# Mixture-of-experts kernel: routed rows gathered by token and added into token sums, with the router worked out between shared units

## The chip, the cores and the metric

One Trainium2 chip, one of its cores. The metric is the device time of one execution in microseconds (us). The times of a kernel are the median of its timed executions; a profiled execution gives the trace, with its own time.

## The reference

The input has 8 sequences of 1024 tokens of width 256, in float32. Two blocks follow each other, each with a residual and a layer norm without learned scale:

```python
x = _layernorm(x + attention(x))          # 16 heads of width 16, softmax over 1024 keys
x = _layernorm(x + ffn(x))

def ffn(x):                               # T = 8192 tokens, 8 experts, inner width 352
    probs = softmax(x @ gate_w.T)
    topk_w, topk_i = top_k(probs, 2)
    topk_w = topk_w / sum(topk_w)
    out = sum over the two experts of topk_w * (silu(x @ w_gate[e]) * (x @ w_up[e])) @ w_down[e]
    sg = sigmoid(x @ shared_gate_w.T)
    return out + sg * (silu(x @ sw_gate) * (x @ sw_up)) @ sw_down
```

## The kernel before

Attention runs first, for 128 pairs of sequence and head; it leaves its context in HBM. On SP's queue it also stores zeros: 136 tiles of 128 x 256 that fill the buffer `rows_in`.

The feed-forward part (`feed_forward`) works in tiles of 128 tokens. A first pipelined pass over the 64 tiles projects the context, adds the residual, normalises, stores the rows in `x1_rows` and takes the logits of the 8 experts and of the shared gate. Beside it the weights are loaded and split into a high and a low float32r part. A product is then three products (low by high, high by low, high by high).

Between that pass and the units the router runs, on DVE almost alone: softmax, largest and second largest probability, their weights, and with two products on PE a prefix count over all tokens that gives each token its two places in `rows_in`. Each of these operations waits for the one before (`r(...)`).

Then come 200 units of 128 rows in three phases. A unit `u` passes through the engines over three steps of the software pipeline: PE turns the rows (`turn_unit`, ff_ps_t), ScalarE and DVE make their high and low parts (ff_uT_hi, ff_uT_lo), PE makes the gate and up products (`gate_up`, ff_ps_g, ff_ps_u), ScalarE and DVE the hidden rows (ff_hid), PE turns those (`turn_hidden`, ff_ps_h), ScalarE and DVE split them (ff_hT_hi, ff_hT_lo), and PE projects down (`project_down`, ff_ps_y). PE's order in step `u` is: `turn_hidden(u-2)`, `gate_up(u-1)`, `turn_unit(u)`, `project_down(u-2)`.

- SEND, 32 units: the shared expert on the first half of the tokens. Beside it GpSimd scatters the rows of all 64 tiles to their places in `rows_in`, twice each: 128 indirect DMAs.
- EXPERTS, 136 units: the routed rows are read from `rows_in` in order, each unit with one expert, whose number PE reads from a table (`expert_of`). The results go to `rows_out`, unweighted.
- SUM, 32 units: the shared expert on the second half. Beside it GpSimd gathers the two results of each token from `rows_out`, again 128 indirect DMAs; DVE weights and adds them to the shared result (`add_experts`), and statistics, inverse, shift and normalising follow for two tiles per unit.

All engines run the units in loops (four units to a body, PE eight), with the numbers of unit and buffer in registers. `u_in`, the rows of a unit, has four buffers; so has `u_out`. SP loads and stores with plain DMAs; the waits for the end of a phase stand on SP and GpSimd: all scatters have landed before the first load from `rows_in`, and all results before the first gather.

Of the kernel before, what the change touches and what calls it, by code (L numbers as in the profile page):

```python
# [5 lines left out]
F32 = mybir.dt.float32  # L6
# [6 lines left out]
P = 128  # L13
# [17 lines left out]
def attention(nc, xT, wqkT, wvT, qk_b, v_b, ctx_out, blank, sem):  # L31
# [66 lines left out]
    with ExitStack() as ctx:  # L98
# [95 lines left out]
        def _(sp):  # L194
# [62 lines left out]
            blanks = blank.shape[0] // P  # L257
            for n in range(HEADS):
# [7 lines left out]
                for j in range(n, blanks, HEADS):  # L266
                    sp.dma_start(blank[j * P:(j + 1) * P, :], zeros[:, :]).then_inc(blanked, 16)
# [12 lines left out]
            sp.wait_ge(blanked, 16 * blanks)  # L280
# [356 lines left out]
def feed_forward(nc, x, ctx_in, outT, out_b, gatesT, w_gate, w_up, w_down, x1_rows, shared_rows,  # L637
                 rows_in, rows_out, out, sem):


# [12 lines left out]
    ROUTED = rows_in.shape[0] // P  # L653
# [38 lines left out]
    PHASES = ((0, HALF), (HALF, HALF + ROUTED), (HALF + ROUTED, UNITS))  # L692
    SEND, EXPERTS, SUM = range(3)
    LAST = HALF + ROUTED
    assert all(a % U == 0 for a, _ in PHASES)

    def units(eng, step, behind, peel=1):


        for ph, (a, b) in enumerate(PHASES):  # L700
            for u in range(a, a + peel * U):
                step(u, u % U, u // U, ph)
            with eng.Fori(a // U + peel, b // U) as i:
                for k in range(U):
                    step(i * U + k, k, i, ph)
        for u in range(UNITS, UNITS + behind):
            step(u, u % U, u // U, None)

    def phase(u, ph):

        if not isinstance(u, int):
            return ph
        return next((p for p, (a, b) in enumerate(PHASES) if a <= u < b), None)

    def rows_of(u, ph):

        ph = phase(u, ph)
        if ph == SEND:
            return tile_of(x1_rows, u), tile_of(shared_rows, u)
        if ph == EXPERTS:  # L720
            return tile_of(rows_in, u - HALF), tile_of(rows_out, u - HALF)
        return tile_of(x1_rows, u - ROUTED), None

    def tile_of(a, t):
        return a[bass.ds(t * P, P), :]
# [5 lines left out]
    with ExitStack() as ctx:  # L731
# [17 lines left out]
        weights = sb("weights", [P, 3, TT, 1])  # L749
        pos = sb("pos", [P, TOPK, TT], mybir.dt.uint32)  # L750
        unit_tab = sb("unit_tab", [1, UNITS], mybir.dt.int32)
        before = sb("before", [P, P], BF16)
        ones = sb("ones", [P, P], BF16)
        to = sb("to", [P, U, TOPK, 2, 1], mybir.dt.uint32)
        wsl = sb("wsl", [P, U, 3, 2, 1])
        stats2 = sb("stats2", [P, U, 2, 6])
        mv2 = sb("mv2", [P, U, 2, 2])
        veps = sb("veps", [P, U, 2, 1])
        rstd2 = sb("rstd2", [P, U, 2, 1])
        shift = sb("shift", [P, U, 2, 1])  # L760
# [7 lines left out]
        wide = [P, TT, NE]  # L768

        with ExitStack() as area:  # L770
# [8 lines left out]

            over("spare", [P, (4 * DK * P + 4 * NC * P + 2 * HC + 3 * U * D + 4 * D)  # L780
                           - (TT * NG + 2 * DK * FI + NC * D + 3 * U * D + 4 * DK * P)])
# [5 lines left out]
        with ExitStack() as area:  # L787
            over("logits_again", [P, TT, NG])
            probs = over("router_probs", wide)
            rest = over("router_rest", wide)  # L790
            first = over("router_first", wide)
            second = over("router_second", wide)
            score = over("router_score", wide)
            order = over("router_order", wide)
            chosen = over("router_chosen", wide, BF16)
            scan = [over(f"router_scan{i}", wide) for i in range(2)]
            place = over("router_place", wide)
            tops = over("router_tops", [P, 5, TT, 1])
            posf = over("posf", [P, TOPK, TT])
            need_i = over("need_i", [P, 2, NE], mybir.dt.int32)  # L800
            need = over("need", [P, 4, NE])
            unit_no = over("unit_no", [1, UNITS])
            unit_ex = over("unit_ex", [1, 2, UNITS])


        with ExitStack() as area:
# [3 lines left out]
            s_in = over("s_in", [P, U, D])  # L810
            sums = over("sums", [P, U, 2, D])
            normed = over("normed", [P, 2, 2, D])
            u_in = over("u_in", [P, U, D])
            y_in = over("y_in", [P, U, 2, TOPK, D])
        u_out = sums[:, :, 0, :]
        x_send = y_in[:, :, 0, :, :]

        ps_t = pb("ps_t", [P, DK, P])
        ps_o = pb("ps_o", [P, D])
        ps_t2 = pb("ps_t2", [P, DK, P])  # L820
        ps_l = pb("ps_l", [P, 64])
# [6 lines left out]
        pr_banks = (ps_o[:, :], ps_u[:, 0:D])  # L828
# [76 lines left out]
        def _(sp):  # L905
# [41 lines left out]
            def load_unit(u, k, ph):  # L947

                wait(sp, y_ev, u - U + 1)
                sp.dma_start(u_in[:, k, :], rows_of(u, ph)[0]).then_inc(u_ld[k], 16)  # L950
# [647 lines left out]
```

## Time and profile before

| | us |
|---|---|
| median of 3 timed executions | 2608.01 (2607.95 to 2609.07) |
| profiled execution, its time | 2610.86 |
| its span, first to last instruction | 2609.1 |
| mean granted TensorE clock | 0.961 |

| engine | busy us | share |
|---|---|---|
| PE (TensorE) | 2395.1 | 92% |
| DVE (VectorE) | 1901.5 | 73% |
| ACT (ScalarE) | 1621.8 | 62% |
| POOL (GpSimd) | 656.4 | 25% |

The shares are means over stages that differ; the stages are what has to be read. The granted clock is a share of 2.4 GHz. A line such as L1488 is a line of the kernel above.

### The profile page before, as it was taken

What the parts mean: (1) busy time and instruction counts of PE and PEld (TensorE: products, weight loads), DVE (VectorE), ACT (ScalarE), POOL (GpSimd) and SP (SyncE); (2) the same over time, 40 slices, a digit from 0 to 9 for tenths busy, and PEclk for the clock granted to TensorE, in tenths of its full rate; (3) what the DMA queues carried; (4) which work ended last, traced back from release to release, by engine and by line L of the source; (5) the groups of instructions that cost most, each with busy time, mean ns of one, the idle gap of its engine ahead of it and who ended that gap; (6) DMA issues with size and microseconds to landing.
All of it is one profiled execution on the core that took longest, in us unless ns stands there. A gap on an engine that the chain in (4) does not pass through costs nothing. (4 is left out here: it accounts for less than half of the span.)

```text
span 2609.1 us, 61776 instructions
## 1 busy us (share of the span) xinstructions
PE 2395.1 (92%) x19410; PEld 1486.2 (57%) x19411; DVE 1901.5 (73%) x2970; ACT 1621.8 (62%) x3313; POOL 656.4 (25%) x896
## 2 busy tenths in 40 slices
PE   7999999999999999999999977668699999997775
PEld 4444444443443443444443356567699999997665
DVE  7889989989889889889889938853334444444776
ACT  3788878878878878878888856322244444443333
POOL 1312213103212212212110025257500000002776
PEclk8999999999999999999999989888899999999887
DMA  4445545545545445545445348546422222223554
GB/s 106 101 86 96 103 79 97 103 78 98 101 80 100 98 79 101 100 77 101 83 93 91 72 151 275 161 146 208 150 71 69 72 70 71 72 72 97 156 165 134
DMA packets 210462, 277.99 MB, mean 107 GB/s; under 512 B 45816, under 2 KB 175192, under 8 KB 210272
## 3 DMA queue, kind: packets, MB, share of 16 engines
q1 hardware_dynamic: 197984, 241.94, 40.7%
q0 software_dynamic: 12288, 33.57, 4.0%
q8 instruction: 113, 1.85, 0.3%
q14 instruction: 77, 0.63, 0.1%
HBM read 91.79 MB, written 81.79 MB: 67 GB/s over the span
## 5 line engine op out<-in xcount | busy, mean ns | idle before, releaser
L472 DVE TENSOR_REDUCE rmax<-ps_rows 128x1 f32<-128x1024 f32 x1024 | 1245.7, 1225 | 150.2 <-PE ps_rows L540 128.2
L429 ACT ACTIVATE probs<-ps_cols 128x512 f32<-128x512 f32 x2048 | 1113.5, 597 | 165.9 <-PE ps_cols L554 89.5
L540 PE MATMUL ps_rows<-k_r,q_r 64*128 64x512 f32 x2048 | 753.0, 448 | 4.9 <-DVE rmax L472 3.2
L554 PE MATMUL ps_cols<-q_r,k_r 64*128 64x512 f32 x2048 | 754.1, 447 | 0.0
L565 PE MATMUL ps_o<-probs,v_st 128*32 128x256 f32 x8192 | 655.0, 391 | 0.0
L554 PEld LDWEIGHTS ps_cols<-q_r,k_r 64*128 64x128 f32 x2048 | 305.5, 185 | 403.1 <-ACT probs L429 300.5
L565 PEld LDWEIGHTS ps_o<-probs,v_st 128*32 128x32 f32 x8192 | 161.3, 108 | 380.0 <-ACT probs L429 265.2
L340 POOL TENSOR_TENSOR mparts<-rmax,zeros 128x8 fp32r<-128x8 f32 x128 | 26.2, 205 | 1165.1 <-DVE rmax L472 1165.1
L540 PEld LDWEIGHTS ps_rows<-k_r,q_r 64*128 64x128 f32 x2048 | 305.4, 187 | 20.8 <-DVE rmax L472 17.8
L1059 POOL DMA_INDIRECT ff_y_in<-rows_out,ff_to x128 | 128.2, 1001 | 559.5 <-issue 559.2
L1338 DVE TENSOR_TENSOR ff_hT_lo<-ff_ps_h,ff_hT_hi 128x384 fp32r<-128x384 f32 x200 | 111.3, 556 | 175.9 <-ACT ff_hT_hi L1140 175.7
L1329 DVE TENSOR_TENSOR ff_hid<-ff_hid,ff_ps_u 128x352 f32<-128x352 f32 x200 | 103.8, 519 | 151.4 <-PE ff_ps_u L1471 151.2
L1130 ACT ACTIVATE ff_uT_hi<-ff_ps_t 128x256 fp32r<-128x256 f32 x200 | 76.9, 385 | 201.6 <-PE ff_ps_t L1459 200.8
L1488 PE MATMUL ff_ps_y<-ff_w_down_hi,ff_hT_lo 128*128 (+1 forms) x600 | 126.5, 320 | 77.1 <-DVE ff_hT_lo L1338 77.1
L1140 ACT ACTIVATE ff_hT_hi<-ff_ps_h 128x384 fp32r<-128x384 f32 x200 | 98.0, 490 | 127.7 <-PE ff_ps_h L1480 124.7
L1135 ACT ACTIVATE ff_hid<-ff_ps_g 128x352 f32<-128x352 f32 x200 | 93.0, 465 | 105.9 <-PE ff_ps_g L1471 105.9
L1488 PEld LDWEIGHTS ff_ps_y<-ff_w_down_hi,ff_hT_lo 128*128 128x128 f32 (+1 forms) x600 | 88.6, 196 | 87.1 <-issue 86.5
L1044 POOL DMA_INDIRECT rows_in<-ff_y_in,ff_to x128 | 123.4, 964 | 39.8 <-issue 36.9
L1480 PE MATMUL ff_ps_h<-ff_ident,ff_hid 128*128 128x128 f32 x600 | 104.6, 285 | 20.6 <-issue 20.3
L1471 PE MATMUL ff_ps_g<-ff_w_gate_hi,ff_uT_lo 128*128 x400 | 119.7, 382 | 1.0 <-DVE ff_uT_lo L1333 1.0
L1145 ACT ACTIVATE ff_sums<-ff_ps_y 128x256 f32<-128x256 f32 x136 | 52.3, 385 | 102.1 <-PE ff_ps_y L1488 102.1
L1459 PE MATMUL ff_ps_t<-ff_ident,ff_u_in 128*128 128x128 f32 x400 | 78.5, 278 | 36.5 <-issue 19.6
(185 smaller groups left out, 3354.3 us busy)
## 6 DMA issues: line engine op xcount, KB each, us to landing
q_r<-parts SPq DMA_DIRECT2D x768, 64.0 KB, 2.3
k_r<-parts SPq DMA_DIRECT2D x768, 64.0 KB, 2.4
rows_in<-zeros SPq DMA_DIRECT2D x136, 128.0 KB, 2.1
ff_u_in<-rows_in SPq DMA_DIRECT2D x136, 128.0 KB, 2.0
rows_out<-ff_sums SPq DMA_DIRECT2D x136, 128.0 KB, 1.9
ctx_d<-ctx_sb SPq DMA_DIRECT2D x8, 1024.0 KB, 4.9
ff_c_in<-ctx_d SPq DMA_DIRECT2D x64, 128.0 KB, 3.0
ff_x_in<-in_x SPq DMA_DIRECT2D x64, 128.0 KB, 2.9
```

What stands on the lines that cost most here:

```text
L429: nc.scalar.activation(probs[:, g % PROBS, j * MM_N:(j + 1) * MM_N], ps_cols[i % BANKS][:, :], ACT.Exp, scale=SCALE).then_inc(exp_done, 1)
L472: nc.vector.tensor_reduce(rmax[:, n % 2, qt:qt + 1], ps_rows[i % 2][:, :], AX.X, ALU.max).then_inc(rows_free, 1)
L540: mm = pe.matmul(ps_rows[i % 2][:, j * MM_N:(j + 1) * MM_N], q_r[HIGH_ROWS:HIGH_ROWS + KP, n % RING, qt * P:(qt + 1) * P], k_r[HIGH_ROWS:H ...
L554: pe.matmul(ps_cols[i % BANKS][:, :], k_r[0:KP, n % RING, kt * P:(kt + 1) * P], q_r[0:KP, n % RING, j * MM_N:(j + 1) * MM_N], start=True, ...
L565: mm = pe.matmul(ps_o[VW * c:VW * (c + 1), :], v_st[:, n % RING, kt, :], probs[:, g % PROBS, c * QC:(c + 1) * QC], start=(kt == 0), stop=( ...
L1044: nc.gpsimd.indirect_dma_start(out=rows_in, out_offset=bass.IndirectOffsetOnAxis(ap=to[:, k, c, h, :], axis=0), in_=x_send[:, k, h, :], in ...
L1059: nc.gpsimd.indirect_dma_start(out=y_in[:, k, h, c, :], out_offset=None, in_=rows_out, in_offset=bass.IndirectOffsetOnAxis(ap=to[:, k, c, ...
L1329: V.tensor_tensor(hid[:, k % 2, 0:FI], hid[:, k % 2, 0:FI], ps_u[:, 0:FI], ALU.mult).then_inc(h_done, 1)
L1338: V.tensor_tensor(hT[1][:, k % 2, :, :], ps_h[:, :, :], hT[0][:, k % 2, :, :].bitcast(F32), ALU.subtract).then_inc(ht_lo, 1)
L1471: mm = pe.matmul(bank[:, 0:FI], uT[a][:, k % 2, d, :], w[b][:, d, bass.ds(e, 1), :].rearrange("p e n -> p (e n)"), start=(n == d == 0), st ...
L1480: mm = pe.transpose(ps_h[:, c, :], hid[:, k % 2, c * P:(c + 1) * P], ident[:, :])
L1488: mm = pe.matmul(ps_y[:, 0:D], hT[a][0:rows, k % 2, c, :], w_dn[b][0:rows, c, bass.ds(e, 1), :].rearrange("p e n -> p (e n)"), start=(n == ...
```

## The change

- The router's serial part keeps only the largest logit and the difference from it. The rest is cut into pieces, one per unit, between DVE's work of shared units 1 to 13 (`router_step`). The prefix counts become products on PE (`count_chosen`, `sum_tiles`, `sum_units`, `pick_by_unit`), whose results say for each unit where its rows begin.
- No row is sent. For a routed unit DVE and PE find the 128 tokens that belong in it (`mark_tiles`, `count_tokens`, `count_inside`, `past_the_last`, `name_tokens`), and GpSimd gathers their rows from `x1_rows`, which now has the 8 combine weights behind each row.
- ScalarE copies the weight of each row (`take_weight`) and scales the result by it; GpSimd adds the result to the token's row in `sums_rows` with an adding scatter (`add_rows`), one at a time: each waits until the one before has landed.
- `sums_rows` starts as the shared result for the first half of the tokens, and as a copy of `x1_rows` for the second half (`copy_tile`). The last phase loads its rows with plain DMAs.
- `u_in` has eight buffers, the last phase's down projections four PSUM banks; the shared result is read five steps behind.
- All units are written out, without loops; shared units have the expert's number as a constant.
- Of attention's 136 zero stores three remain.

```diff
-            blanks = blank.shape[0] // P
...
-                for j in range(n, blanks, HEADS):
-                    sp.dma_start(blank[j * P:(j + 1) * P, :], zeros[:, :]).then_inc(blanked, 16)
+                if n < len(blanks):
+                    sp.dma_start(blanks[n], zeros[:, 0:blanks[n].shape[1]]).then_inc(blanked, 16)
...
+            def copy_tile(t):
+                sp.dma_start(tile_of(sums_rows, t), tile_of(x1_rows, t)).then_inc(copied, 16)
+
+            def store_weights():
+                sp.wait_ge(rt, R_COMB)
+                sp.dma_start(x1_rows[0:T, D:DW].rearrange("(t p) e -> p t e", p=P), comb[:, :, :]).then_inc(comb_st, 16)
...
+            for u in range(UNITS + 11):
+                if phase(u) in (SEND, SUM):
+                    load_unit(u)
+                if phase(u) == SEND:
+                    copy_tile(HALF + u)
+                if u == 12:
+                    store_weights()
+                if phase(u - 4) == SEND:
+                    store_shared(u - 4)
+                if phase(u - 5) == SUM:
+                    load_sums(u - 5 - LAST)
+                if phase(u - 10) == SUM:
+                    store_sums(u - 10 - LAST)
...
-            def send(u, k, i):
-                pool.wait_ge(send_ld[k], 2 * 16 * (i + 1))
-                hold(pool, passed, slot_done, 2 * u + 1)
-                for h in range(2):
-                    for c in range(TOPK):
-                        nc.gpsimd.indirect_dma_start(
-                            out=rows_in, out_offset=bass.IndirectOffsetOnAxis(ap=to[:, k, c, h, :], axis=0),
-                            in_=x_send[:, k, h, :], in_offset=None).then_inc(sent[k], 16)
...
+            def gather(u):
+                pool.wait_ge(token_done, u - HALF + 1)
+                pool.wait_ge(y_ev, u - U2 + 1)
+                nc.gpsimd.indirect_dma_start(
+                    out=u_in[:, u % U2, :], out_offset=None, in_=x1_rows,
+                    in_offset=bass.IndirectOffsetOnAxis(ap=token[:, u % NT_RING, :], axis=0)).then_inc(gathered[u % U2], 16)
+
+            def add_rows(u):
+                pool.wait_ge(y_ev, u + 1)
+
+                if u > HALF:
+                    pool.wait_ge(added[(u - 1) % U], 16 * (turn_of(u - 1, U) + 1))
+                nc.gpsimd.indirect_dma_start(
+                    out=sums_rows, out_offset=bass.IndirectOffsetOnAxis(ap=token[:, u % NT_RING, :], axis=0),
+                    in_=u_out[:, u % U, :], in_offset=None, compute_op=ALU.add).then_inc(added[u % U], 16)
...
+                if phase(u - 6) == EXPERTS:
+                    add_rows(u - 6)
+                if phase(u) == EXPERTS:
+                    gather(u)
...
+            def take_weight(u):
+                e = act.value_load(unit_tab[0:1, u - HALF:u - HALF + 1], min_val=0, max_val=NE - 1)
+                act.wait_ge(gathered[u % U2], 16 * (turn_of(u, U2) + 1))
+                nc.scalar.activation(w_row[:, u % U, :], u_in[:, u % U2, bass.ds(e + D, 1)], ACT.Copy
+                                     ).then_inc(w_done, 1)
...
+                    act.wait_ge(added[u % U], 16 * (turn_of(u - U, U) + 1))
+                act.wait_ge(w_done, u - HALF + 1)
+                nc.scalar.activation(u_out[:, u % U, :], ps_y[:, 0:D], ACT.Identity, scale=w_row[:, u % U, :]
+                                     ).then_inc(y_ev, 1)
...
+            def router_step(u):
+                if u == 1:
+                    softmax()
+                elif u == 2:
+                    dve.wait_ge(tables, TABLES)
+                    largest(probs, tops[:, 0, :, :])
+                elif u == 3:
+                    lowest_index(first)
+                    without_first()
...
+            def mark_tiles(u):
...
+                V.tensor_scalar(reached[:, j % 2, :], lane[:, :], tile_from[:, j:j + 1], None, ALU.is_ge
+                                ).then_inc(mark_done, 1)
+
+            def count_inside(u):
...
+                V.tensor_scalar(before_it[:, :], cnt_banks[j % 2][:, 0:P], slot_no[:, j:j + 1], 0.0,
+                                ALU.is_le, ALU.add, accum_out=inside[:, u % U2, :]).then_inc(inside_done, 1)
...
+                V.tensor_scalar(beyond[:, u % U2, :], inside[:, u % U2, :], float(P), spare_row[:, :],
+                                ALU.is_ge, ALU.mult).then_inc(beyond_done, 1)
...
+                V.scalar_tensor_tensor(token[:, u % NT_RING, :], inside[:, u % U2, :], cnt_banks[j % 2][:, P:P + 1],
+                                       beyond[:, u % U2, :], ALU.add, ALU.add).then_inc(token_done, 1)
...
+            def count_tokens(u, e):
+                j = u - HALF
+                pe.wait_ge(mark_done, j + 1)
+                if j >= 2:
+                    pe.wait_ge(token_done, j - 1)
+                pe.matmul(cnt_banks[j % 2][:, 0:P + 2], reached[:, j % 2, :],
+                          counts[:, bass.ds(e, 1), :].rearrange("p e n -> p (e n)"), start=True, stop=True
+                          ).then_inc(count_done, 1)
```

## Rows read from the trace of the kernel before

**Rows 1.** Stages: start:end, us, busy us (instructions) per engine, PEclk, DMA share, GB/s.
```profile
0.00:1526.60 1526.60, 1500.13 (x13440) 632.46 (x13441) 1336.14 (x1421) 1192.32 (x2280) 301.24 (x484) 0.99 0.48 91
...
1675.80:1711.70 35.90, 1.04 (x2) 0.13 (x2) 30.43 (x69) 0.83 (x2) 0.22 (x2) 0.50 0.12 38
1711.70:1877.30 165.60, 128.90 (x811) 119.81 (x811) 65.28 (x187) 43.72 (x96) 123.29 (x128) 0.89 0.57 192
1877.30:2390.50 513.20, 501.57 (x3603) 494.89 (x3604) 209.47 (x424) 228.68 (x551) 0.03 (x1) 1.00 0.22 72
2390.50:2598.20 207.70, 140.29 (x788) 132.75 (x787) 141.29 (x448) 71.30 (x148) 156.41 (x188) 0.84 0.51 152
2598.20:2609.10 10.90, 0.02 (x1) 0.00 (x0) 5.84 (x20) 3.27 (x6) 2.67 (x5) 0.54 0.28 96
```

**Rows 2.** Timeline round the router: start, us, engine, instruction, [idle before <-releaser].
```profile
1673.54 0.61 PE L1433 MATMUL ff_ps_h<-ff_gates,ff_x1T 128*128 128x9 f32 x4 [0.47 <-ACT ff_x1T L1107]
...
1674.43 1.04 POOL L1029 IOTA ff_router_order<- 128x512 f32 x1 [5.30 <-DVE ff_logits L1200]
...
1678.21 0.69 DVE L1240 TENSOR_REDUCE ff_router_tops<-ff_router_probs 128x64 f32<-128x512 f32 x1 [0.97 <-ACT ff_router_tops L1124]
...
1711.78 0.68 PE L1459 MATMUL ff_ps_t<-ff_ident,ff_u_in 128*128 128x128 f32 x2 [19.60 <-issue]
...
1721.81 0.52 PE L1488 MATMUL ff_ps_y<-ff_w_down_hi,ff_hT_hi 128*128 x3
```

**Rows 3.** Scatters of the first shared stage: timeline of POOL, then the chain.
```profile
1714.40 0.96 POOL L1044 DMA_INDIRECT rows_in<-ff_y_in,ff_to  x1 [0.30 <-issue]
...
1872.75 2.40 DMA rows_in<-ff_y_in,ff_to
```

**Rows 4.** Gathers of the last stage, by source line: ns min/median/max; landing in us.
```profile
L1059 POOL DMA_INDIRECT ff_y_in<-rows_out,ff_to x128: 942/969/1225, 2390.5 to 2589.3; - x128
...
DMA to landing us min/median/max: 2.7/2.8/4.0
```

**Rows 5.** Routed stage: down projections in the chain, and PE's loop head.
```profile
1909.49 1.10 PE ff_ps_y L1488 x9
1913.07 1.09 PE ff_ps_y L1488 x9
...
1938.97 1.17 PE ff_ps_y L1488 x9
...
1906.78 0.31 PEld L1480 LDWEIGHTS ff_ps_h<-ff_ident,ff_hid 128*128 128x128 f32 x3 [0.77 <-issue]
```

**Rows 6.** The router's count product, by source line.
```profile
L1451 PE MATMUL ff_ps_g<-ff_router_chosen,ff_before x1: 609/609/609, 1691.1 to 1691.1; 128*128 128x512 bf16 x1
```

**Rows 7.** Timeline: DVE's shared result, then one step of the routed stage.
```profile
1884.71 0.48 DVE L1354 SCALAR_TENSOR_TENSOR ff_sums<-ff_ps_y,ff_wsl,ff_u_in 128x256 f32<-128x256 f32 x1 [0.25 <-PE ff_ps_y L1488]
...
2001.59 0.52 DVE L1329 TENSOR_TENSOR ff_hid<-ff_hid,ff_ps_u 128x352 f32<-128x352 f32 x1 [0.89 <-PE ff_ps_u L1471]
2001.74 0.38 ACT L1130 ACTIVATE ff_uT_hi<-ff_ps_t 128x256 fp32r<-128x256 f32 x1 [0.72 <-PE ff_ps_t L1459]
2002.15 0.42 DVE L1333 TENSOR_TENSOR ff_uT_lo<-ff_ps_t,ff_uT_hi 128x256 fp32r<-128x256 f32 x1
2002.83 0.38 ACT L1145 ACTIVATE ff_sums<-ff_ps_y 128x256 f32<-128x256 f32 x1 [0.70 <-PE ff_ps_y L1488]
2002.87 0.57 PE L1471 MATMUL ff_ps_g<-ff_w_gate_hi,ff_uT_lo 128*128 x2
2003.68 0.56 DVE L1338 TENSOR_TENSOR ff_hT_lo<-ff_ps_h,ff_hT_hi 128x384 fp32r<-128x384 f32 x1 [1.10 <-ACT ff_hT_hi L1140]
```

**Rows 8.** DMA: software queue (packets, MB, share of 16 engines); gate weights' load.
```profile
q0 software_dynamic: 12288, 33.57, 4.0%
...
ff_gates<-in_gatesT SPq DMA_DIRECT2D x1, 9.0 KB, 3.3
```

**Rows 9.** Timeline near the end: DVE's statistics of one unit.
```profile
2596.64 0.74 DVE L1373 BATCH_NORM_STATS2 ff_stats<-ff_sums 128x6 f32<-128x256 f32 x2
```

More of the change, by code:

```diff
@@ L691, in feed_forward, with phase, turn_of, token_tile @@
     HALF = TT // 2
-    PHASES = ((0, HALF), (HALF, HALF + ROUTED), (HALF + ROUTED, UNITS))
+    LAST = HALF + ROUTED
     SEND, EXPERTS, SUM = range(3)
[L694 to L722, printed above, removed]
+    U2 = 2 * U
+    NT_RING = 4 * U
+    SR = 6
+    DW = D + NE
+    def phase(u):
+        return SEND if 0 <= u < HALF else EXPERTS if HALF <= u < LAST else SUM if LAST <= u < UNITS else None
+    def turn_of(u, n):
+        return (u - HALF if phase(u) == EXPERTS else token_tile(u)) // n
+    def token_tile(u):
+        return u if phase(u) == SEND else u - ROUTED
     def tile_of(a, t):
-        return a[bass.ds(t * P, P), :]
+        return a[bass.ds(t * P, P), 0:D]
     def body(k, i, lag):
@@ new lines, in keep @@
+            def keep(out, base, pattern, by_lane):
+                nc.gpsimd.affine_select(out=out, in_=out, compare_op=ALU.is_gt, fill=0.0, base=base,
+                                        pattern=pattern, channel_multiplier=by_lane).then_inc(tables, 1)
+            for ones_in in (upto, after, below, ones):
+                nc.gpsimd.memset(ones_in[:, :], 1.0).then_inc(tables, 1)
+            nc.gpsimd.memset(counts[:, :, :], 0.0).then_inc(tables, 1)
+            iota(lane[:, :], [[1, P]], 0)
@@ L1166, in _ @@
-            units(act, unit, 5, peel=2)
+                    nc.scalar.activation(normed[:, q % 2, h, :], s_in[:, q % SR, h, :], ACT.Identity,
+                                         bias=shift[:, q % SR, h, :], scale=rstd2[:, q % SR, h, :]).then_inc(f_norm, 1)
+            for u in range(UNITS + 8):
+                if phase(u - 2) is not None:
+                    turned_hidden(u - 2)
+                if phase(u - 1) is not None:
+                    gate(u - 1)
+                if phase(u) is not None:
+                    turned_unit(u)
+                if phase(u) == EXPERTS:
+                    if u == HALF:
+                        act.wait_ge(rt, R_ALL)
+                    take_weight(u)
+                if phase(u - 7) == SUM:
+                    normalise(u - 7 - LAST)
+                if phase(u - 2) == EXPERTS:
+                    result(u - 2)
@@ L1259, in _ @@
-            r(V.tensor_tensor(tops[:, 2, :, :], tops[:, 0, :, :], tops[:, 1, :, :], ALU.add))
-            r(V.reciprocal(tops[:, 3, :, :], tops[:, 2, :, :]))
-            for c in range(TOPK):
-                r(V.tensor_tensor(weights[:, c, :, :], tops[:, c, :, :], tops[:, 3, :, :], ALU.mult))
-            r(V.tensor_tensor(chosen[:, :, :], first[:, :, :], second[:, :, :], ALU.add))
-            assert n[0] == R_CHOSEN
-            dve.wait_ge(rcount, 2)
-            totals = ps_u[:, 0:TT * NE].rearrange("p (t e) -> p t e", e=NE)
```

673 lines of the change are left out of this document (355 added, 318 removed).

## The prediction

> **What bounds the kernel now.** I first cut the execution into stages [rows 1]. Attention, up to 1526.6 us, is not touched except for some zero stores on SP's queue. The feed-forward part is where the change works, and TensorE is busy to very different degrees in it: 3% of the router's 35.9 us, 78% of the first shared units, 98% of the routed units, 68% of the last shared units. The last column but two of the same rows (the granted clock) falls to 0.50 after the router's idle time, that is 1.2 GHz, and is 0.84 to 0.89 in both shared stages against 1.00 in the routed one.
>
> The router is pure serial time: PE's last logits start at 1673.54 and its first unit at 1711.78 [rows 2], while DVE walks through some 70 dependent operations. The first shared stage is set by GpSimd: 128 scatters, each 0.96 us with 0.30 us before the next [rows 3], make 161 us, and the next stage's first load can only start 2.40 us after the last of them was issued. The last stage is set by GpSimd too: 128 gathers of 0.97 us and 32 pairs of small operations [rows 4], 156 of 208 us busy, the rest gaps of about 0.3 us per instruction. In the routed stage nothing waits on anything but PE: successive units start their down projection 3.58 us apart, with about 0.9 us more at the head of each loop body of eight units (PE idles 0.77 us there), so that eight take 1938.97 - 1909.49 = 29.48 us, 3.69 each [rows 5].
>
> So 200 units at 3.69 us would be 737 us, while the stretch from PE's first unit to the end of its last one, 1711.78 to 2598.2, is 886 us. Some 150 us of it, and the 38 us gap in front, are what the change can reach.
>
> **The change, part by part, as a sum of the new span.**
>
> 1. Start of the first unit. Only the largest logit and the difference stay ahead of the units. PE now waits for the tables that GpSimd fills after the logits: one index table of 1.04 us [rows 2] and five small fills or waits, about 0.3 us each with their gaps. That puts the first turn at about 1676.9 instead of 1711.78: 34.9 us less. It also keeps the clock up, since PE stands still for some 3 us, not for 36.
>
> 2. Unit pace with constants for the experts and no loops. A unit is 3.58 us of PE work. Shared units lose the loop head (0.9 us in eight). Routed units lose it too, but get one more product (130 columns bf16) each. The nearest row is the 512-column one of 0.61 us at half clock [rows 6]: in proportion 130/512 x 0.61 / 2 = 0.08 us, with its weight load about 0.11 us; the bounds are 0.05 and 0.3 us (the whole 0.61 at full clock). I take 0.11, so a routed unit is again 3.69 us. 64 x 3.576 + 136 x 3.69 = 229 + 502 = 731 us.
>
> 3. The router between shared units. DVE gets some 17 us of operations in steps 1 to 13, nearly all of the same 0.69 us kind as now [rows 2]. A shared step has 0.42 + 0.56 + 0.52 + 0.48 us of DVE work [rows 7]; with three or four router operations of 0.72 us it is 4.2 to 4.8 us, above 3.58. Such a block stands ahead of the next low part of the hidden rows, on which PE's down projection waits, so about 0.85 us is lost in each of six steps, 1.4 us more in the softmax step: 7 us. PE's own counting products, some 30 small ones, add 3 us. Sum 10 us; bounds 3 (all of DVE's part fits into its idle time) and 20 us (all of it adds).
>
> 4. The weights of all tokens go out as 8192 pieces of 32 bytes on SP's queue, ahead of later unit loads. The nearest row is the load of the gate weights, 256 such pieces of 36 bytes landing in 3.3 us [rows 8]; if all but 2 us of it were the pieces, 8192 would take 42 us, if it is latency they take a few us. Loads run five units (18 us) ahead, so this costs 0 in the likely case and at most 24 us. I take 0.
>
> 5. Gather and scatter-add. A routed unit now needs one gather and one scatter-add on GpSimd: 2 x 1.26 = 2.5 us of issuing, inside 3.69 us. But each add also waits until the one before has landed, so the pace is the larger of 3.69 us and the add's time from issue to landing plus about 0.3 us to the next. The trace has no add. From below it is the plain scatter, 2.40 us [rows 3]. From above it is scatter plus a full gather, 2.40 + 2.8 = 5.2 us [rows 3, 4], as if the old row came back in a transfer of its own; without a second issue (0.97 us) it is 4.2 us. Which end is nearer? The time on the DMA engines is small: the 256 transfers of the software queue took 4.0% of 16 engines' span [rows 8], 0.04 x 2609 x 16 / 256 / 16 = 0.41 us of each engine per transfer. A second stream of reads doubles that and adds one memory access: about 2.9 to 3.3 us. That is below the 3.4 us that fit, by little. I take the cost as nothing; the cover is PE's 3.69 us.
>
> The Trainium skill ("Collectives: The Full Stack", section "The bandwidth ceiling") says that an adding transfer is slower because it "needs two source reads" on one ring, and halves the rate, not because of the arithmetic; 128 KB over 16 engines at half of its 31 GB/s is an estimate of 0.53 us instead of 0.26, which by itself leaves the sum as it is.
>
> 6. ScalarE gets per routed unit a register load and a 128x1 copy. They fall between the copy of the turned rows (ends 2002.12) and the result (starts 2002.83) [rows 7], a hole of 0.7 us. DVE gets four small operations, one of them just ahead of the low part of the turned rows, which ends 0.3 us before PE needs it (2002.57 against 2002.87). Bounds: 0 and 0.3 us a unit (41 us). I take 0 here.
>
> The Trainium skill ("DMA: Bandwidth & Descriptors", section "Latency and other measured facts") speaks against this part with a floor of about 600 ns for a tensor load; with the copy that fills the hole of rows 7 entirely. PE's own such loads show no gap inside a loop body in this trace, and by the rule the forecast would move towards the rival "longer unit" below.
>
> 7. The last stage. With two gathers of sums and no weighting on DVE, GpSimd has about 1 us and DVE 2.9 us per unit, below 3.58; loads run three steps ahead. Counted in item 2. The last down projection is followed by statistics, inverse, normalising and storing of the last units; now 2598.23 to 2609.1, 10.9 us [rows 1]. Results are now read five steps late, which leaves three units' sums, statistics (0.74 us [rows 9]) and stores: 11.3 us.
>
> Sum: first turn 1676.9; end of the first down projection 9.1 us later (10.5 us now, from 1711.78 to 1722.33 [rows 2]; less 2.0 us that the half clock costs the first unit's 3.8 us of gate and up products and its turns; plus 0.6 us for the router's exponentials ahead of ScalarE's first copy); 199 more units, 731 x 199/200 = 727; router 10; tail 11.3. Together 2434. The attention's 133 fewer zero stores I count as nothing, since PE is 98% busy there behind DVE; bounds 0 and -5 us. The profiled execution's time is its span plus 1.8 us, and 2.9 us above the median of the three timed ones, so the median would be 2433 us.
>
> **The rivals.**
> - *The add sets the pace, still faster.* If an add takes 3.5 to 4.6 us, a routed unit takes that plus 0.3: 3.8 to 4.9 us, 136 x (0.1 to 1.2) = +15 to +165 us, 2448 to 2598. For it: the nearness of 3.3 and 3.4 us. Against: the 0.41 us on the engines.
> - *The add sets the pace and it is slower than before.* The saving of 175 us is spent at 175 / 136 = 1.29 us a unit, that is from a pace of 4.98 us, an add of 4.7 us. At 5.2 us the pace is 5.5: 2433 + 136 x 1.81 = 2679 us. It needs an add of twice the plain scatter.
> - *Longer unit.* PE waits for ScalarE's register load or DVE's extra operations, 0.1 to 0.3 us in each of 136 units, or the router's blocks and the small pieces stall more than counted: +15 to +60 us, 2448 to 2495.
> - *Slower first units.* The written-out code has to be fetched. Attention is already written out and runs 13,440 products in 1527 us, 8.8 per us, against 7.0 in the routed stage [rows 1], at 98% busy; so I give it no chance of its own.
>
> **Numbers.** As forecast, 2418 to 2447: 0.55. Add pace, still faster: 0.22. Slower by the add: 0.10. Longer unit or shared stage: 0.13. The range leaves out the slower case and the upper part of the add pace (above 2525, about 0.06) and 0.03 below: 2418 to 2525. A measurement of this kernel can tell about 0.2% from no change. Faster by more than that 0.88, within it 0.02, slower 0.10.
>
> **What would show it.** PE's first unit at 1677 +- 2; the clock at 1.00 through the shared units; units 1 to 13 with some waits of PE for DVE's hidden low part; the routed units 3.69 us apart, with PE over 95% busy there. If the add sets the pace, GpSimd's scatter-add lines sit idle until the landing of the add before, ScalarE's result waits for a free buffer, and the clock falls below 1.00 in the routed stage. The prediction is wrong if an add takes over 3.4 us from issue to landing, or if a unit's chain is longer than PE's work.

## The result and the profile after

| | before | after |
|---|---|---|
| median, us | 2608.32 | 2582.67 |
| range, us | 2607.95 to 2609.07 | 2580.66 to 2583.01 |
| profiled span, us | 2609.1 | 2578.9 |
| mean granted clock in the span | see [rows 1] by stage | 0.984 |

The ratio is 0.990, with an interval of 0.9883 to 0.9917: faster by 26 us. The forecast was 2433 us, faster by 175 us, and its range ended at 2525. So 149 us of the expected gain are missing. Nearly all of them are in one stage. These are the stages of the changed kernel: start:end, length, busy time (instructions) of PE, PEld, DVE, ACT, POOL, then the granted clock, DMA share and GB/s.

```profile
1676.00:1700.00 24.00, 18.45 (x105) 16.68 (x106) 16.04 (x30) 8.23 (x18) 1.26 (x5) 0.79 0.32 88
1700.00:1720.00 20.00, 19.82 (x133) 18.86 (x132) 13.66 (x28) 5.53 (x13) 0.00 (x0) 0.91 0.29 80
1720.00:1814.00 94.00, 94.00 (x691) 92.37 (x690) 58.86 (x159) 35.57 (x82) 5.92 (x6) 1.00 0.44 108
1814.00:2453.00 639.00, 561.16 (x3726) 503.16 (x3724) 309.48 (x1050) 267.39 (x684) 342.70 (x265) 0.99 0.36 58
2453.00:2579.00 126.00, 103.67 (x721) 99.92 (x721) 85.04 (x276) 68.33 (x145) 29.88 (x65) 0.92 0.54 163
```

Against [rows 1], the router's 36 us of stopped PE are gone and the shared units run with PE 100% busy at clock 1.00 from 1720 us on. But the routed units, in which PE was 98% busy before, now take 639 us with PE at 88%. GpSimd is only 54% busy there, so no engine looks full. Three views tell why: GpSimd's adds by source line (ns min/median/max, first and last start in us, us from issue to landing), GpSimd's waits (total us, times, longest), and the chain of waits from 2000 us on (start, us, what):

```profile
L1091 POOL DMA_INDIRECT sums_rows<-ff_u_out,ff_token x136: 1552/1588/1628, 1814.3 to 2453.1; - x136
...
DMA to landing us min/median/max: 3.5/3.8/5.6
```

```profile
POOL sums_rows L1091 <- DMA sums_rows<-ff_u_out,ff_token: 226.7, 120, 3.5
```

```profile
1999.85 3.83 DMA sums_rows<-ff_u_out,ff_token
2003.67 0.02 issue
2003.70 0.02 POOLq L1090
2003.71 0.53 issue
2004.24 0.02 POOLq L1081
2004.26 0.19 issue
2004.45 3.82 DMA sums_rows<-ff_u_out,ff_token
```

The chain holds nothing but adds: 3.82 us from the start of the issue to the landing, 0.78 us until GpSimd issues the next one, 4.60 us in all. Of the 0.78 us, 0.53 lie between the wait for the landing (L1090) and the next wait in GpSimd's queue (L1081); the profile shows nothing in them. 135 intervals lie between the first and the last add, (2453.1 - 1814.3) / 135 = 4.73 us each on average; some adds land in up to 5.6 us. Compare the plain scatter in [rows 3]: 0.96 us to issue, 2.40 us to land, and 0.30 us to the next. On GpSimd's own timeline (start, us, instruction, [idle before <-releaser]) the same stretch looks half empty, and the releaser named in the bracket is the clue, not the idle time:

```profile
1999.85 1.59 POOL L1091 DMA_INDIRECT sums_rows<-ff_u_out,ff_token  x1 [1.75 <-DMA sums_rows<-ff_u_out,ff_token]
2001.74 0.99 POOL L1082 DMA_INDIRECT ff_u_in<-x_rows,ff_token  x1 [0.30 <-issue]
2004.45 1.59 POOL L1091 DMA_INDIRECT sums_rows<-ff_u_out,ff_token  x1 [1.73 <-DMA sums_rows<-ff_u_out,ff_token]
```

PE feels the adds through the gathers. The gather of unit u stands behind the add of unit u-6 on GpSimd, so its rows come late. PE's waits between 1830 and 2453 us (total, times, longest), while its clock shows 0.99 against the routed stage's 1.00 of before:

```profile
PE ff_ps_y L1596 <- issue: 38.8, 94, 0.6
PE ff_ps_t L1562 <- DMA ff_u_in<-x_rows,ff_token: 37.1, 50, 2.1
```

The second line is the late rows. For the first the profile names no releaser; in the timeline these are gaps of about 0.4 us at the down projection.

The rule that each add waits for the one before is the kernel's own, and it has a reason. The Trainium skill ("DMA: Bandwidth & Descriptors", section "Rules for kernel authors") states that an adding transfer reads its destination and writes it later with nothing holding the bytes between, so that another add landing in between is lost. No run here shows a lost add, since none leaves adds to the same rows unordered.

### The profile page after: what moved, and what is told of

Its sections match the earlier page's. It is cut to its first block and busy times, and to the rows that moved or that the text cites. A ratio compares the mean times of both kernels' runs of the same rounds, so it can differ in the third digit from the quotient of the medians.

```text
span 2578.9 us, 59288 instructions
## 1 busy us (share of the span) xinstructions
PE 2418.1 (94%) x19578; PEld 1465.7 (57%) x19578; DVE 1937.5 (75%) x3364; ACT 1658.0 (64%) x3449; POOL 755.7 (29%) x926
## 5 line engine op out<-in xcount | busy, mean ns | idle before, releaser
L1091 POOL DMA_INDIRECT sums_rows<-ff_u_out,ff_token x136 | 215.8, 1587 | 264.3 <-DMA sums_rows<-ff_u_out,ff_token 226.7
L1082 POOL DMA_INDIRECT ff_u_in<-x_rows,ff_token x136 | 134.4, 988 | 163.0 <-DVE ff_token L1409 127.8
L1596 PE MATMUL ff_ps_y<-ff_w_down_hi,ff_hT_lo 128*128 (+1 forms) x528 | 113.2, 322 | 40.1 <-issue 38.8
L1191 ACT ACTIVATE ff_u_out<-ff_ps_y,ff_w_row 128x256 f32<-128x256 f32 x136 | 64.4, 474 | 102.2 <-PE ff_ps_y L1596 102.0
L1419 DVE TENSOR_TENSOR ff_uT_lo<-ff_ps_t,ff_uT_hi 128x256 fp32r<-128x256 f32 x200 | 84.7, 423 | 55.3 <-ACT ff_uT_hi L1166 50.8
L1574 PE MATMUL ff_ps_g<-ff_w_gate_hi,ff_uT_lo 128*128 (+1 forms) x400 | 116.9, 374 | 1.0 <-DVE ff_uT_lo L1419 1.0
L1596 PEld LDWEIGHTS ff_ps_y<-ff_w_down_hi,ff_hT_lo 128*128 128x128 f32 x528 | 78.3, 188 | 64.6 <-issue 60.7
```

What stands on the lines that cost most here:

```text
L1082: nc.gpsimd.indirect_dma_start(out=u_in[:, u % U2, :], out_offset=None, in_=x1_rows, in_offset=bass.IndirectOffsetOnAxis(ap=token[:, u % N ...
L1091: nc.gpsimd.indirect_dma_start(out=sums_rows, out_offset=bass.IndirectOffsetOnAxis(ap=token[:, u % NT_RING, :], axis=0), in_=u_out[:, u % ...
L1574: mm = pe.matmul(bank[:, 0:FI], uT[a][:, u % 2, d, :], weights_of(w[b], d, P, e), start=(n == d == 0), stop=(n == 2 and d == DK - 1))
L1596: mm = pe.matmul(y_bank(u)[:, 0:D], hT[a][0:rows, u % 2, c, :], weights_of(w_dn[b], c, rows, e), start=(n == c == 0), stop=(n == 2 and c = ...
```

## The experiments

Two theories stood at the start. *The chain*: issue, landing and restart of one add after another set the pace, and all other parts of the forecast hold. *A longer unit*: something else in the written-out routed unit (GpSimd's two issues, ScalarE's register loads, the gathers) is what takes 4.6 us. The kernel before ran beside each of them on the same chip: at 2609.14 us for experiments 1, 2, 3 and the first part of 8, at 2610.17 us for 4, 5, 6 and the second part of 8, and at 2609.96 us for 7.

**1. A plain scatter instead of an add.** The adding of rows is left out; the waits, the issues, the bytes stored and the rest stay.

```diff
-                    in_=u_out[:, u % U, :], in_offset=None, compute_op=ALU.add).then_inc(added[u % U], 16)
+                    in_=u_out[:, u % U, :], in_offset=None).then_inc(added[u % U], 16)
```

> The routed results are scattered without adding (the last of a row's writes stays; the sums of experts and of the residual are left out for those rows); the wait for the transfer before stays. Chain theory (a routed unit takes an add's time from issue to landing, 3.8 us, plus 0.8 us until the next is issued): a plain scatter lands in 2.4 us, 3.2 us in all, below the 3.64 us that PE needs, so the routed stage is PE's again: 136 x (4.73 - 3.64) = 148 us less than the changed kernel's 2583, about 2435. Rival, the serial wait alone (whatever is transferred, one at a time costs 4.6 us): 2575 to 2583. Rival, GpSimd's two issues per unit: 2.6 us with plain ones, also 2435; told from the chain theory by the run with two buffers.

Measured: 2435.26 us (2434.84 to 2435.68), ratio 0.933 (0.9311 to 0.9348). By source line, the same instruction without the add:

```profile
L1091 POOL DMA_INDIRECT sums_rows<-ff_u_out,ff_token x136: 969/987/1008, 1812.5 to 2302.4; - x136
its engine sat idle before it (us, times) until:
  ACT ff_u_out L1191: 187.0, 131
  DMA sums_rows<-ff_u_out,ff_token: 7.7, 3
...
DMA to landing us min/median/max: 2.4/2.4/3.7
```

The wait for the add before is still in the program, but it holds GpSimd only three times; now GpSimd waits for results, that is for PE. The pace is (2302.4 - 1812.5) / 135 = 3.63 us. One operand of one instruction is worth 147 us, and without it the kernel takes nearly what was forecast for the whole change (2433). This leaves no room for a longer unit.

The restart of 0.78 us is not the price of every wait. Here GpSimd waits for ScalarE's result last, and issues 0.28 us after its end (2003.56 + 0.47 = 2004.03):

```profile
2003.56 0.47 ACT L1191 ACTIVATE ff_u_out<-ff_ps_y,ff_w_row 128x256 f32<-128x256 f32 x1 [0.22 <-PE ff_ps_y L1596]
2004.31 0.99 POOL L1091 DMA_INDIRECT sums_rows<-ff_u_out,ff_token  x1 [1.35 <-ACT ff_u_out L1191]
```

It takes over 0.7 us where the landing of the transfer before is what comes last. No run changes the order of the two waits, so why this wait is the dearer one stays open.

**2. Two buffers of sums in turn.** Even units add into one buffer, odd ones into another, each add waits for the last but one, and GpSimd adds the two buffers in the last stage.

```diff
-                if u > HALF:
-                    pool.wait_ge(added[(u - 1) % U], 16 * (turn_of(u - 1, U) + 1))
+                if u - 2 >= HALF:
+                    pool.wait_ge(added[(u - 2) % U], 16 * (turn_of(u - 2, U) + 1))
...
-                    out=sums_rows,
+                    out=(sums_rows, sums_b)[u % 2],
...
+            merge(0)
+            merge(1)
             for q in range(HALF):
+                if q + 2 < HALF:
+                    merge(q + 2)
                 inverse(q, q % SR)
```

> Two sum buffers in HBM, odd units add into one and even units into the other, so an add waits for the one before the last; the second buffer is zeroed during attention (65 stores) and GpSimd adds it in the last stage (1.4 us a unit, where it has 1 of 3.6 us to do). Nothing is left out. Chain theory: two adds may be in flight, (3.8 + 0.8) / 2 = 2.3 us, GpSimd issues 1.59 + 0.99 + 2 x 0.3 = 3.2 us a unit, so PE sets 3.64 us: about 2435 to 2445. Rival, the DMA engines' rate for adding (two in flight take twice as long each): the landing time goes from 3.8 to some 8 us and the time stays at 2575 to 2590. Rival, GpSimd's issuing with a pause of 0.8 us at each wait: 1.59 + 0.99 + 2 x 0.8 = 4.2 us a unit, 2583 - 136 x 0.5 = 2515.

Measured: 2453.75 us (2453.02 to 2455.3), ratio 0.9402 (0.9387 to 0.9418). The adds by source line, now into two buffers:

```profile
L1098 POOL DMA_INDIRECT sums_rows<-ff_u_out,ff_token x68: 1552/1588/1630, 1810.1 to 2295.9; - x68
L1098 POOL DMA_INDIRECT sums_b<-ff_u_out,ff_token x68: 1552/1586/1605, 1813.3 to 2299.6; - x68
...
  ACT ff_u_out L1208: 114.9, 135
...
DMA to landing us min/median/max: 3.6/3.8/5.5
```

An add still takes 1.59 us to issue and 3.8 us to land; what has gone is the waiting, and before its adds GpSimd now waits for results alone (114.9 us in 135 cases). That also rules out the rival that experiment 1 left, GpSimd's two issues per unit: they are as long here as in the changed kernel. The pace is (2299.6 - 1810.1) / 135 = 3.63 us again, PE's. At that pace an add is issued only about 0.2 us before the one before it lands, so these runs do not show what two adds that move data at the same time would cost each other. But the time is 18.5 us above experiment 1. That part is in the last stage (experiment 4).

**3. Two buffers, but each add still waits for the one just before.** The same kernel with `u - 1` in place of `u - 2`. It tells the wait from everything else that the second buffer brings.

> The same two buffers, loads and merging as in e2_two, but each add waits for the one right before it, as in the changed kernel. Chain theory: 4.73 us a unit as before, 2583 us, within 10 us (the last stage has one more load and a GpSimd addition per unit, hidden below 3.6 us). If e2_two is faster than this, the wait alone is what made it so. Rival, the two buffers themselves help (other HBM rows): this run comes out near e2_two.

Measured: 2601.25 us (2598.72 to 2606.54), ratio 0.9973 (0.9957 to 0.9988). GpSimd waits for adds again, now for those into the other buffer:

```profile
POOL sums_rows L1098 <- DMA sums_b<-ff_u_out,ff_token: 110.7, 58, 3.3
POOL sums_b L1098 <- DMA sums_rows<-ff_u_out,ff_token: 101.6, 56, 2.9
```

Changing one number in a wait costs 147.5 us, the same as the adding itself in experiment 1. Both are needed for the loss: a long landing, and a wait for it. Above the changed kernel it is 18.6 us, more than the 10 us allowed for here. The profiled executions put it behind the adds: from the last add to the end it takes 152.0 us, as in experiment 2 (151.7), against 125.8 in the changed kernel, while the last add starts 6.9 us earlier (2446.2 against 2453.1). That is the price of merging again.

**4. The merge kept apart from the shift.** In experiment 2 PE waited 18.7 us for VectorE in the last stage, and VectorE's shift of a tile, a 128x2 operation, was long. This is one step of that stage in the timeline of experiment 2, first GpSimd, then VectorE (start, us, instruction, [idle before <-releaser]):

```profile
2330.76 0.70 POOL L1121 TENSOR_TENSOR ff_rstd<-ff_veps,ff_minus_half 128x2 f32<-128x2 f32 x1
2331.42 1.28 POOL L1129 TENSOR_TENSOR ff_s_in<-ff_s_in,ff_s_b 128x512 f32<-128x512 f32 x1
...
2331.49 1.23 DVE L1471 SCALAR_TENSOR_TENSOR ff_shift<-ff_mv,ff_rstd 128x2 f32<-128x2 f32 x1 [0.70 <-POOL ff_rstd L1121]
2332.65 0.55 DVE L1441 TENSOR_TENSOR ff_hT_lo<-ff_ps_h,ff_hT_hi 128x384 fp32r<-128x384 f32 x1
```

The edit puts the merge behind the shift:

```diff
-            merge(0)
-            merge(1)
+            for q in range(3):
+                merge(q)
             for q in range(HALF):
-                if q + 2 < HALF:
-                    merge(q + 2)
                 inverse(q, q % SR)
+                if q + 3 < HALF:
+                    pool.wait_ge(f_shift, q + 1)
+                    merge(q + 3)
```

> Two buffers of sums in turn, as in the kernel with two buffers, but GpSimd's merging product for tile q+3 waits until VectorE has made the shift of tile q, so the two no longer overlap. Complete computation. Theory (while GpSimd adds 512 columns, a small VectorE instruction on operands in SBUF waits for it: the shift took 1.23 us beside the merge and 0.16 us without): the shift is back near 0.16 us, PE's waits of the last stage go, and the time falls from 2453.8 to 2435 to 2440 us. Rival (the merge delays VectorE wherever it stands): another VectorE instruction grows by about 1 us per unit instead, and the time stays near 2450 to 2456 us. Rival (the rest of the 18 us is the extra loads of sums): the shift is short and the time is still above 2445 us.

Measured: 2432.58 us (2430.93 to 2432.99), ratio 0.9319 (0.9306 to 0.9332). The same step in its timeline, GpSimd and then VectorE:

```profile
2341.22 1.28 POOL L1129 TENSOR_TENSOR ff_s_in<-ff_s_in,ff_s_b 128x512 f32<-128x512 f32 x1 [0.27 <-DVE ff_shift L1472]
...
2340.98 0.16 DVE L1472 SCALAR_TENSOR_TENSOR ff_shift<-ff_mv,ff_rstd 128x2 f32<-128x2 f32 x1 [0.70 <-POOL ff_rstd L1121]
2341.05 0.55 DVE L1442 TENSOR_TENSOR ff_hT_lo<-ff_ps_h,ff_hT_hi 128x384 fp32r<-128x384 f32 x1
2341.58 0.52 DVE L1433 TENSOR_TENSOR ff_hid<-ff_hid,ff_ps_u 128x352 f32<-128x352 f32 x1
```

All 32 shifts took 0.16 us here. In experiment 2 they were, by source line:

```profile
L1471 DVE SCALAR_TENSOR_TENSOR ff_shift<-ff_mv,ff_rstd x32: 161/1228/1240, 2318.2 to 2447.1; 128x2 f32<-128x2 f32 x32
```

The shift is at 0.16 us again, and 21 us have gone, slightly more than the 18.5 sought. In experiment 2, 29 of the 32 shifts lay beside a merge and took 1.21 to 1.24 us; the three that did not took 0.16. The merge now lies beside two larger VectorE operations that read one operand from PSUM, and neither grows (0.55 and 0.52 us). So what stalled was not VectorE as such but, of the operations seen here, the one with both operands in SBUF, for as long as the merge ran: in experiment 2 the shift ended 0.02 us after it. That agrees with the Trainium skill ("SBUF — State Buffer", section "SBUF: two separate sides"): a VectorE operation with two SBUF inputs and a GpSimd operation that reads SBUF share a pair of ports, and whichever starts first holds it for the whole instruction. This kernel is the fastest of those with the whole computation in them.

**5. No gathers.** The routed units' rows are loaded from consecutive places by SyncE; the choice of rows is left out.

```diff
-                if phase(u) == EXPERTS:
-                    gather(u)
...
+            def load_routed(u):
+                ...
+                sp.dma_start(u_in[:, u % U2, :], x1_rows[bass.ds((u - HALF) % TT * P, P), :]
+                             ).then_inc(gathered[u % U2], 16)
```

> As the changed kernel, but the routed units' input rows are loaded by plain transfers of SyncE from 128 consecutive rows, instead of being gathered by token on GpSimd; the choice of the rows is left out, the adds and their waits stay. Theory (a chain from add to add: issue 1.59 us, flight 2.2 us, restart 0.7 to 0.8 us, with the gather's issue hidden in the flight): the pace stays 4.5 to 4.7 us a unit and the time 2565 to 2590 us. Rival (the gather stands in the chain, by its issue of 0.99 us or by delaying the add's transfer in the queue): pace 3.65 to 4.0 us, time 2440 to 2490 us. In between: the restart alone gets shorter by some tenths.

Measured: 2585.89 us (2582.78 to 2589.01), ratio 0.9908 (0.989 to 0.9926), no faster than the changed kernel. The pace is (2461.8 - 1810.6) / 135 = 4.82 us, a little over the 4.5 to 4.7 expected: an add is issued in 1.54 us here but lands in 4.0. So the gathers were not in the chain. The chain of waits of this kernel shows that the restart is not theirs either:

```profile
1999.12 3.97 DMA sums_rows<-ff_u_out,ff_token
2003.09 0.03 ACTq L1198
2003.12 0.05 issue
2003.16 0.48 ACT ff_u_out L1199
2003.65 0.17 issue
2003.82 3.88 DMA sums_rows<-ff_u_out,ff_token
```

3.97 us to land and 0.73 us to the next issue. With the rows always there, PE runs ahead until ScalarE's results wait for a free buffer. ScalarE's line of results (L1199) sat idle for the landings of adds in 95 cases, for 287.8 us:

```profile
  DMA sums_rows<-ff_u_out,ff_token: 287.8, 95
```

That is the sign which the prediction named for this rival, and in the changed kernel the late gathers stopped PE first. The chain names ScalarE's result as the releaser of the add, but this is not so: with four buffers of results, the one that a landing sets free is that of a unit three further on than the add's, and the add's own result had been ready for some 14 us (three paces of 4.8 us). Both the result and the add were released by the landing; the add came 0.73 us after it.

**6. Half the rows in each add.** The other 64 rows of each routed unit are left out of the sums.

```diff
-                    ...token[:, u % NT_RING, :], axis=0),
-                    in_=u_out[:, u % U, :],
+                    ...token[0:64, u % NT_RING, :], axis=0),
+                    in_=u_out[0:64, u % U, :],
```

> As the changed kernel, but each add sends 64 rows instead of 128; the other 64 rows of each routed unit are left out of the sums. Theory A (issue and flight of an add are mostly per row): issue 0.8 to 1.0 us, landing 2.2 to 2.8 us, so the chain falls under PE's pace of 3.63 us and the time is 2434 to 2445 us. Theory B (mostly fixed): issue 1.3 to 1.6 us, landing 3.3 to 3.8 us, pace 4.2 to 4.6 us, time 2510 to 2580 us.

Measured: 2480.8 us (2479.16 to 2482.44), ratio 0.9505 (0.9488 to 0.9522), between the two theories. The adds by source line:

```profile
L1091 POOL DMA_INDIRECT sums_rows<-ff_u_out,ff_token x136: 1396/1435/1491, 1814.6 to 2350.8; - x136
...
DMA to landing us min/median/max: 3.0/3.2/4.6
```

The issue is what theory B said, the landing lies between, and the pace of (2350.8 - 1814.6) / 135 = 3.97 us is 3.2 plus the same restart. Both numbers are mostly fixed: of 3.8 us, 0.6 go with half of the rows. The time falls by 102 us all the same, since each unit follows the chain (135 x 0.76 = 103 us); another 0.3 us would have brought it down to PE's pace.

**7. Half the rows, plain.** The edits of experiments 6 and 1 together.

> As the changed kernel, but each routed unit sends 64 of its 128 rows, and they overwrite instead of being added; the other rows and the adding are left out. It completes a table of four (64 or 128 rows, plain or adding), of which three stand: plain 128 rows issue 0.99 us and landing 2.4, adding 128 rows 1.59 and 3.8, adding 64 rows 1.44 and 3.2. Theory (adding has a price for each row, on top of a fixed one): the plain transfer gains less from halving than the adding one, issue 0.85 to 0.95 us and landing 2.0 to 2.2 us, time 2433 to 2438 us. Rival (the price of a row is the same for both, and all of adding's extra is fixed): issue 0.84 us and landing 1.8 us.

One profiled execution: 2432.08 us, beside 2609.96 of before. The scatters by source line:

```profile
L1091 POOL DMA_INDIRECT sums_rows<-ff_u_out,ff_token x136: 895/912/927, 1812.2 to 2302.3; - x136
...
DMA to landing us min/median/max: 2.3/2.3/4.1
```

| median us, issue / landing | 128 rows | 64 rows |
|---|---|---|
| plain | 0.99 / 2.4 | 0.91 / 2.3 |
| adding | 1.59 / 3.8 | 1.44 / 3.2 |

Adding costs 0.60 us of issue at 128 rows and 0.52 at 64, and 1.4 and 0.9 us of landing. So its issue is dearer by a nearly fixed amount. Of the 1.4 us of landing 0.5 go with half of the rows; on a straight line through these two points about 1.0 us would grow with the rows and 0.4 be fixed. This is an estimate from two points, and no run shows whether 64 rows are spread over the DMA engines as 128 are. The plain landing fell less than either theory said, from 2.4 to 2.3.

**8. The whole router ahead of the units.** First in the changed kernel:

```diff
             less_the_largest()
+            for u in range(14):
+                router_step(u)
             for u in range(UNITS + 8):
...
-                router_step(u)
```

(and PE's four counting steps moved from units 6, 8, 10 and 12 to ahead of the first).

> All of the router's pieces and PE's four counting steps run before the first unit instead of between units 1 and 13; all else as in the changed kernel. DVE has 17 us of these operations, the hand-overs to PE and back some 6 us, and the half clock after idling costs about 4 us in the first units; what the pieces cost between the units now (about 9 us) comes back. By the forecast's sizes +18 us, 2601; if the pieces between units were nearly free, +27 us, 2610; if they cost all that they take, 0, 2583.

Measured: 2588.58 us (2587.41 to 2596.04), ratio 0.9927 (0.9909 to 0.9945). That is 5.9 us above the changed kernel, a third of what was expected. The first add came 9.8 us later (1824.1 us), the last one 5.7 us later (2458.8). The same edit was then made on the kernel of experiment 4, where no chain of adds stands behind it:

> The kernel with two buffers and the merge apart, with the whole router ahead of the first unit instead of between the first shared units. In the changed kernel this cost 5.9 us, where 18 were expected, and the first add came 9.8 us later, the last one 5.7 us later. Theory (the move between the units is worth the time that PE idles at the router less what the pieces cost between the units, 10 us, and the chain of adds took up 4 of them): 9 to 12 us above the kernel with the merge apart. Rival (the move is worth the 14 pieces' whole PE wait of 18 to 20 us once PE sets the pace): 17 to 21 us above.

Measured: 2444.07 us (2443.2 to 2444.78), ratio 0.9364 (0.935 to 0.9379), 11.5 us above experiment 4, as the theory said. PE's first unit starts at 1696.99 instead of 1677.2 us, 19.8 us later; the first add comes at 1823.1 instead of 1810.8, 12.3 later. The difference, 7.5 us, is what the router costs when it lies between the units. My figure of 18 us had put 27 us on the router ahead of the units (17 + 6 + 4 for the half clock) and given 9 back; measured are 19.8 and 7.5. The other 4 us that the changed kernel took up in its stage of adds (mean interval 4.70 against 4.73 us) are seen, but no run shows how.

## Why the prediction was wrong

The failed step is the fifth, the size of an add with its restart, whose cost I took as nothing. I had the mechanism and its condition right (the pace is the larger of PE's unit and an add with its restart; wrong if an add takes over 3.4 us to land), and it is the rival "the add sets the pace, still faster" that came true. I took 2.9 to 3.3 us for the landing and 0.3 us for the restart, together 3.2 to 3.6 and so under 3.69; they are 3.8 and 0.78, together 4.60. In detail:

- *Issue.* I left it at the plain scatter's 0.96 us [rows 3]. It is 1.59: 0.63 us more.
- *Flight after the issue.* 3.82 - 1.59 = 2.23 us, against 2.40 - 0.96 = 1.44 of the plain scatter: 0.79 us more. I had derived some 0.5 to 0.9 us from the load on the DMA engines and one memory access, and by itself that would have passed.
- *Restart.* I took the 0.30 us that lies between two scatters which wait for nothing [rows 3]. After the landing of an add it is 0.73 to 0.78 us, some 0.45 more.

The flight was within my estimate, and with it alone the circle is 0.96 + 2.23 + 0.30 = 3.49 us, still under 3.69. Either of the other two was enough to pass it: 4.12 us with the issue, 3.97 with the restart, 4.60 with both. So the cover was gone by a term that the prediction had left at the plain scatter's size as much as by the landing that it discussed. By the rival's own arithmetic a landing of 3.82 us and 0.30 to the next make 4.12, 58 us more and 2491 us, inside my range; the restart's 0.48 us in each unit (65 us) is what carried the time beyond it. With the long landings the mean is 4.73, and 135 x (4.73 - 3.69) = 140.4 us. The first add came at 1814.3, where the sum gives 1811.2 (1676.9 + 9.1 + 10 + 114.4 for 32 units, and 0.8 for the last result): 3.1 us. From the last add to the end it took 125.8 us, where the sum leaves 124.9. 140.4 + 3.1 + 0.9 = 144.4 us, and the spans of 2578.9 and 2434 lie 144.9 apart. The other 5 us of the missing gain are in the step from span to median: I put the median 1.1 us below the span, and it came out 3.8 us above it (2582.67 against 2578.9), since the profiled execution was the fastest of the four. My bounds were 2.40 and 5.2; from 3.4 the pace reacts one to one and below it not at all. A value near that edge, with 0.22 and 0.10 for the two cases on the other side, deserved more: two of its terms were each read from a neighbour in another situation. My estimate by the Trainium skill's halved rate for an adding transfer ("Collectives: The Full Stack", section "The bandwidth ceiling") was 0.27 us more, and the runs show 1.4 us more of landing, so that rule covers only the smaller part of the price here.

The other steps, read best in experiments 1 and 4, where the adds hold nobody:

1. *First unit.* Forecast 1676.9; it turned at 1679.2 in the changed kernel and at 1677.2 in experiment 4. But the cause was wrong: PE did not wait for GpSimd's tables. The changed kernel's chain of waits shows the last rows being stored and read back, while GpSimd's last table was filled at 1677.25 us, and in experiment 4 at 1675.36:

```profile
1673.61 3.30 DMA x_rows<-ff_x
...
1677.06 2.03 DMA ff_u_in<-x_rows
1679.09 0.14 issue
1679.22 0.67 PE ff_ps_t L1562 x2
```

2. *Unit pace.* The count product takes 0.07 us in the chain, not 0.11, and a routed unit of experiment 1 takes 3.63 us, not 3.69. From the last add to the end it is 2433.1 - 2302.4 = 130.7 us, not 124.9 (see the seventh step). 135 x 0.06 = 8 us too many and 6 too few nearly cancel, so that 2435 and 2433 us lie so close together is partly luck.
3. *Router between units.* 7.5 us by experiment 8, forecast 10, bounds 3 to 20. The sum is near, but its parts are not. I had 7 us of PE waiting for VectorE and 3 us of counting products. In experiment 4 PE waits only 1.4 us for VectorE between 1680 and 1812 us, so most of the rest, some 6 us, is PE's own counting products: the unit step that holds the first of them takes 7.14 us (turns at 1702.42 and 1709.56), where with the router ahead it takes 3.57. The 36 us at half clock of [rows 1] are gone, though not at once: the clock is 0.79 up to 1700 us and 0.91 up to 1720, where I had expected 1.00.
4. *Small pieces.* They landed in 8.3 us and nothing waited for them. The row of the page's DMA issues in the changed kernel (count, KB each, us to landing):

```profile
x_rows<-ff_router_score SPq DMA_DIRECT2D x1, 256.0 KB, 8.3
```

The sixth step, *ScalarE's load and VectorE's extras*: ScalarE idles 37.4 us ahead of 136 weight copies, 0.27 us each. All of it lies in its idle time: the pace of 3.63 us leaves nothing for it. The Trainium skill's floor of about 600 ns for a tensor load ("DMA: Bandwidth & Descriptors", section "Latency and other measured facts") is not what the changed kernel's rows show: the 136 loads (L1179) took 0.28 us in the median and 0.48 at most, and they brought no longer unit.

The seventh, *last stage and tail*, was some 6 us short. In experiment 1 PE's last product ends at 2417.61 us and the span at 2433.1: 15.5 us, where I had 11.3. The other 1.6 us are in the last 32 units.

## What to carry to other kernels

Where one transfer waits for another, price the whole circle (issue, flight to the landing, restart after the wait), each term by itself, and take each from a row in the same situation: a gap between two instructions that wait for nothing is no restart after a landing. If the circle ends near the pace that it must fit under, treat it as open, or break it: two destinations in turn, added up at the end, took the whole 150 us back once the adding up was kept apart from the shift. When GpSimd is given an elementwise operation, place it beside VectorE operations that do not read both operands from SBUF.

## What the runs showed of the hardware that I had not expected

- An indirect transfer that adds takes 1.59 us to issue and 3.8 us to land for 128 rows of 1 KB, against 0.99 and 2.4 for a plain one.
- GpSimd issued the next add 0.73 to 0.78 us after the landing that it had waited for (changed kernel, experiment 5), but 0.28 us after a result of ScalarE (experiment 1) and 0.30 us after the end of the issue before when it waited for nothing.
- A 128x2 operation on VectorE took 1.23 us beside GpSimd's addition of 512 columns and 0.16 us without it. On the path to PE, 29 of these and the waits behind them were worth 21 us.
- 8192 pieces of 32 bytes landed in 8.3 us, where the 256 of the gate weights had taken 3.3 [rows 8]: about 1 ns a piece on average, far below the 42 us of my upper bound.
